# Expert attention of a two-stage transformer block: where the attention probabilities are split into float16 halves

## The edit

After the exponents of a pair, ScalarE rounds its probabilities in SBUF to float16 (`round_probs`) and GpSimd subtracts to get the low half (`split_probs`), before the turn. TensorE then turns both halves, each 8 blocks of 128x128 in float16, into the two halves of the same PSUM tile, read as float16 (`turned_half`). ScalarE and VectorE now each copy one turned half to SBUF; VectorE's copy waits for TensorE and no longer for ScalarE's.

```diff
--- before.py
+++ after.py
@@ -645,11 +645,13 @@
     t.gates = ctx.enter_context(nc.sbuf_tensor("gates", [P, 3], F32))
     t.settled = ctx.enter_context(nc.semaphore("settled"))
     t.order = ctx.enter_context(nc.sbuf_tensor("order", [P, E], F32))
+    t.ident16 = ctx.enter_context(nc.sbuf_tensor("ident16", [P, P], F16))
     with ExitStack() as inner:
         raw = inner.enter_context(nc.sbuf_tensor("gates_raw", [P, 2], F32))
         loaded = inner.enter_context(nc.semaphore("gates_loaded"))
         tanh_done = inner.enter_context(nc.semaphore("tanh_done"))
         zeroed = inner.enter_context(nc.semaphore("zeroed"))
+        drawn = inner.enter_context(nc.semaphore("drawn"))
         block = inner.enter_context(nc.Block())
 
         @block.sync
@@ -665,7 +667,9 @@
                 nc.gpsimd.memset(t.order[:, e:e + 1], float(E - e))
             pool.wait_ge(zeroed, 1)
             nc.gpsimd.affine_select(out=t.ident[:], in_=t.ident[:], compare_op=ALU.not_equal, fill=1.0, base=0,
-                                    pattern=[[-1, P]], channel_multiplier=1)
+                                    pattern=[[-1, P]], channel_multiplier=1).then_inc(drawn, 1)
+            pool.wait_ge(drawn, 1)
+            nc.gpsimd.tensor_copy(t.ident16[:], t.ident[:])
 
         @block.scalar
         def _(act):
@@ -712,6 +716,7 @@
         summed = partial[:].rearrange("p h t e d -> p (h t) e d")
         v_sb = sb("v", [P, 2, 2, 2, ST, DH], F16)
         probs = sb("probs", [P, 2, 2, ST, S])
+        probs16 = sb("probs16", [P, 2, 2, ST, S], F16)
         neg_max = sb("neg_max", [P, 2, 2 * ST])
         probsT = sb("probsT", [P, 2, 2, 2, ST, S], F16)
         headsT = sb("headsT", [P, 2, S])
@@ -728,10 +733,15 @@
         low_stored = sem("low_stored")
         mixed_read, v_summed, v_high, v_ready = sem("mixed_read"), sem("v_summed"), sem("v_high"), sem("v_ready")
         score_done, max_done, exp_done = sem("score_done"), sem("max_done"), sem("exp_done")
+        probs_rounded, probs_split = sem("probs_rounded"), sem("probs_split")
         probs_high, probs_low = sem("probs_high"), sem("probs_low")
         turned_done = sem("turned_done")
         pv_done, heads_read = sem("pv_done"), sem("heads_read")
         src_stored, headsT_stored, gateT_stored = sem("src_stored"), sem("headsT_stored"), sem("gateT_stored")
+
+        def turned_half(n, k):
+
+            return pair_ps[n][:, k * ST * S:(k + 1) * ST * S].bitcast(F16)
 
         def later(s):
 
@@ -859,9 +869,19 @@
                 v = v_sb[:, j % 2].rearrange("p k h t d -> p k (h t) d")
                 nc.gpsimd.tensor_tensor(v[:, LO], summed[:, :, 2, :], v[:, HI], ALU.subtract).then_inc(v_ready, 1)
 
+            def split_probs(i, s):
+
+                pool.wait_ge(probs_rounded, 1 if i is None else PAIRS * i + s + 2)
+                n = 0 if i is None else (s + 1) % 2
+                nc.gpsimd.tensor_tensor(probs16[:, LO].rearrange("p h t s -> p (h t s)"),
+                                        probs[:, n].rearrange("p h t s -> p (h t s)"),
+                                        probs16[:, HI].rearrange("p h t s -> p (h t s)"), ALU.subtract)\
+                    .then_inc(probs_split, 1)
+
             rstd_of(0)
             for k in range(2):
                 sum_halves(None, 0, k)
+            split_probs(None, 0)
 
             def batch(i, par, last):
                 chain.iteration(i)
@@ -873,6 +893,7 @@
                     if s == 0 and not last:
                         rstd_of(i + 1)
                     if s < PAIRS - 1 or not last:
+                        split_probs(i, s)
                         sum_halves(i, s, 1, last)
 
             every_pair_of_batches(pool, batch)
@@ -1013,9 +1034,10 @@
 
             def turned_low(i, j):
 
-                dve.wait_ge(probs_high, PAIRS * i + j + 1)
-                low_part(nc, probsT[:, j % 2, LO].rearrange("p h t s -> p (h t s)"), pair_ps[j % 2][:],
-                         probsT[:, j % 2, HI].rearrange("p h t s -> p (h t s)")).then_inc(probs_low, 1)
+                dve.wait_ge(turned_done, 2 * (PAIRS * i + j) + 2)
+                dve.wait_ge(pv_done, PAIRS * i + j + 1)
+                nc.vector.tensor_copy(probsT[:, j % 2, LO].rearrange("p h t s -> p (h t s)"), turned_half(j % 2, LO))\
+                    .then_inc(probs_low, 1)
 
             moments_of(0)
             normalise(0)
@@ -1137,11 +1159,20 @@
                 if k == 1:
                     step.then_inc(exp_done, 1)
 
+            def round_probs(i, s):
+
+                act.wait_ge(exp_done, 1 if i is None else PAIRS * i + s + 2)
+                if i is not None:
+                    act.wait_ge(turned_done, 2 * (PAIRS * i + s) + 2)
+                n = 0 if i is None else (s + 1) % 2
+                nc.scalar.copy(probs16[:, HI].rearrange("p h t s -> p (h t s)"),
+                               probs[:, n].rearrange("p h t s -> p (h t s)")).then_inc(probs_rounded, 1)
+
             def turned_high_part(i, j):
 
-                act.wait_ge(turned_done, PAIRS * i + j + 1)
+                act.wait_ge(turned_done, 2 * (PAIRS * i + j) + 1)
                 act.wait_ge(pv_done, PAIRS * i + j + 1)
-                nc.scalar.copy(probsT[:, j % 2, HI].rearrange("p h t s -> p (h t s)"), pair_ps[j % 2][:])\
+                nc.scalar.copy(probsT[:, j % 2, HI].rearrange("p h t s -> p (h t s)"), turned_half(j % 2, HI))\
                     .then_inc(probs_high, 1)
 
             def values_high(i, j):
@@ -1158,6 +1189,7 @@
             job_high(None, "qkT0+", qk_parts(0))
             for k in range(2):
                 exponent(None, PAIRS - 1, k, 0)
+            round_probs(None, 0)
             job_high(None, "qkT1+", qk_parts(1))
             read_qk(None, 3)
 
@@ -1170,6 +1202,7 @@
                     turned_high_part(i, s)
                     if more:
                         exponent(i, s, 1, par if s < PAIRS - 1 else nxt)
+                        round_probs(i, s)
                     values_high(i, s)
                     if s < PAIRS - 2 or not last:
                         job_high(i, turn_job(s), qk_parts(s), last)
@@ -1270,18 +1303,20 @@
 
             def turn_probs(i, j):
 
-                pe.wait_ge(exp_done, PAIRS * i + j + 1)
-                for k in range(2):
-                    for kt in range(ST):
-                        for qt in range(ST):
-                            at = (2 * k + kt) * S + qt * P
-                            mm = nc.tensor.transpose(pair_ps[j % 2][:, at:at + P],
-                                                     probs[:, j % 2, k, qt, kt * P:(kt + 1) * P], t.ident[:])
-                mm.then_inc(turned_done, 1)
+                for half, ready in ((HI, probs_rounded), (LO, probs_split)):
+                    pe.wait_ge(ready, PAIRS * i + j + 1)
+                    for k in range(2):
+                        for kt in range(ST):
+                            for qt in range(ST):
+                                at = (2 * k + kt) * S + qt * P
+                                mm = nc.tensor.transpose(turned_half(j % 2, half)[:, at:at + P],
+                                                         probs16[:, half, k, qt, kt * P:(kt + 1) * P], t.ident16[:])
+                    mm.then_inc(turned_done, 1)
 
             def weigh_values(i, j):
 
                 pe.wait_ge(v_ready, PAIRS * i + j + 1)
+                pe.wait_ge(probs_high, PAIRS * i + j + 1)
                 pe.wait_ge(probs_low, PAIRS * i + j + 1)
                 for kt in range(ST):
                     for n, (a, b) in enumerate(PASSES):
```

## What the kernel has to compute

```python
q = rope(einsum('bsd,hdp->bhsp', x, Wq))                 # 16 heads of 64
k = rope(einsum('bsd,hdp->bhsp', x, Wk))
gv = gate(x, Wsel_v)                                     # top 2 of 8 experts
v = einsum('bsd,bhse,hedp->bhsp', x, gv, Wv)
att = softmax(einsum('bhsp,bhtp->bhst', q, k) / sqrt(64), axis=-1)
o = einsum('bhst,bhtp->bhsp', att, v)
```

## Baseline

| | |
|---|---|
| time, median of 3 | 3206.71 us |
| profiled execution's own time | 3211.2 us |
| its span | 3209.4 us |
| TensorE (PE) busy | 2848.2 us, 89% |
| VectorE (DVE) busy | 2487.7 us, 78% |
| ScalarE (ACT) busy | 1568.8 us, 49% |
| GpSimd (POOL) busy | 1214.0 us, 38% |
| 1100 to 2200 us (expert attention): PE / DVE / ACT / POOL busy | 1013.11 / 926.74 / 513.42 / 598.47 us |
| one short pair: from its scores (1477.77 us) to the next (1486.44 us) | 8.67 us |
| 1100 to 2200 us, granted TensorE clock | 1.00 of full speed |

### Profiler output for the unedited kernel

One profiled execution on the slowest core, in us unless ns is written; L12 is line 12 of the kernel. 1 busy time (PEld: TensorE's weight loads), 2 busy tenths in 40 slices (PEclk: granted clock), 3 DMA queues, 4 the chain that ended last, 5 costly groups with the idle time before them and its releaser, 6 DMA issues. The chain is left out here.

```text
span 3209.4 us, 65205 instructions
## 1 busy us (share of the span) xinstructions
PE 2848.2 (89%) x23344; PEld 1992.8 (62%) x23344; DVE 2487.7 (78%) x4406; ACT 1568.8 (49%) x3865; POOL 1214.0 (38%) x1410
## 2 busy tenths in 40 slices
PE   5888888888789999999999999999599999999997
PEld 3666666666545555555555555555378888888886
DVE  5676767676678888888888888888398888887875
ACT  5576767676634444444444444444243434343432
POOL 2232323333335555555555555555112222222222
PEclk9999999999989999999999999999799999999998
DMA  2111111111000000000000000000797878888881
GB/s 93 38 36 38 36 38 36 38 36 39 26 30 32 31 25 30 29 33 32 26 31 32 33 32 29 32 32 19 190 223 163 204 173 203 180 199 186 188 193 47
DMA packets 94004, 249.58 MB, mean 78 GB/s; under 512 B 10176, under 2 KB 55872, under 8 KB 77376
## 3 DMA queue, kind: packets, MB, share of 16 engines
q1 hardware_dynamic: 93760, 246.39, 30.4%
HBM read 210.70 MB, written 35.65 MB: 77 GB/s over the span
## 5 line engine op out<-in xcount | busy, mean ns | idle before, releaser
L145 PE MATMUL b_shared<-expert_weights,b_srcT 128*128 128x512 f16 (+1 forms) x4032 | 923.8, 376 | 17.7 <-DVE b_mixed L997 16.3
L145 PE MATMUL c_acc<-output_weights,expert_weights 128*128 128x256 f16 x4096 | 683.7, 274 | 0.0
L145 PEld LDWEIGHTS b_shared<-expert_weights,b_srcT 128*128 128x128 f16 x4032 | 383.2, 98 | 418.0 <-issue 30.8
L145 PE MATMUL c_acc<-c_output_low,expert_weights 128*128 128x256 f16 x2048 | 561.8, 274 | 20.2 <-DVE expert_weights L1567 20.2
L1663 ACT CAST expert_weights<-c_gated 128x1024 f16<-128x1024 f32 x256 | 259.1, 1012 | 543.1 <-DVE c_gated L1560 325.2
L309 POOL TENSOR_SCALAR a_probs<-a_probs,a_inv_sum 128x256 f32<-128x256 f32 x512 | 240.4, 483 | 563.6 <-DVE a_inv_sum L366 562.1
L844 POOL TENSOR_TENSOR b_partial<-b_mixed 128x512 f32<-128x512 f32 x256 | 363.4, 1419 | 214.6 <-DVE b_mixed L997 195.2
L145 PEld LDWEIGHTS c_acc<-output_weights,expert_weights 128*128 128x128 f16 x4096 | 403.2, 98 | 50.5 <-issue 0.3
L1134 ACT ACTIVATE b_probs<-b_pair,b_neg_max 128x256 f32<-128x256 f32 x512 | 239.1, 475 | 369.9 <-DVE b_neg_max L1005 369.9
L1567 DVE TENSOR_TENSOR expert_weights<-c_gated,expert_weights 128x1024 f16<-128x1024 f32 x256 | 312.3, 1220 | 102.7 <-ACT expert_weights L1663 98.5
L1560 DVE TENSOR_TENSOR c_gated<-expert_weights,c_headsT 128x1024 f32<-128x1024 f32 x256 | 321.4, 1256 | 64.0 <-DMA expert_weights<-gateT_scratch 48.6
(11 more groups left out here) (130 smaller groups left out, 4673.7 us busy)
## 6 DMA issues: line engine op xcount, KB each, us to landing
expert_weights<-gateT_scratch SPq DMA_DIRECT2D x256, 512.0 KB, 11.8
headsT_scratch<-b_headsT SPq DMA_DIRECT2D x64, 256.0 KB, 2.4
c_headsT<-headsT_scratch SPq DMA_DIRECT2D x32, 512.0 KB, 12.0
a_raw_next<-in_b_weights SPq DMA_DIRECT2D x16, 656.0 KB, 4.0
b_raw_next<-in_c_wo SPq DMA_DIRECT2D x16, 512.0 KB, 3.6
a_x_in<-in_x SPq DMA_DIRECT2D x16, 256.0 KB, 3.5
a_ctx_raw<-in_ctxT SPq DMA_DIRECT2D x16, 256.0 KB, 3.6
a_mask<-in_mask SPq DMA_DIRECT2D x16, 256.0 KB, 2.7
```

Of the source, the lines that this page charges most:

```text
L145: mm = nc.tensor.matmul(out, lhs(a), rhs(b), start=(first and n == 0), stop=(last and n == len(PASSES) - 1))
```

## On the chip

Run time went up by 9.0%.

The kernel after takes 3496.76 us (median of four, 3490.21 to 3500.69) beside 3206.46 us before: a ratio of 1.0902, 95% interval 1.0883 to 1.092, so about 290 us slower.

The account below looks back on a forecast made before the run. The prediction took expert attention to be bound by TensorE, busy 1013 of 1100 us. Delays of 14 + 13 us, minus 10 us for a lighter VectorE, made 17 us slower: 3223 us, range 3180 to 3275.

Parts of the forecast that it names:

- VectorE's copy: In each expert-attention pair: plain copy replaces the 1.22 us low part and 0.34 us wait, perhaps 1.0 us, some 0.5 us less.
- GpSimd's new subtraction: GpSimd, each pair: 1024 columns subtracted, 2.6 us by the 1.39 us for 512.
- room on average: GpSimd in expert attention: busy 598 of 1100 us, 5.6 + 2.6 of 10.3 us a pair with the subtraction.
- the sum: Expert attention: 14 us on short pairs, 13 us on pairs already waiting, minus 10 us for lighter VectorE: 17 us slower.
- ScalarE's added cast: ScalarE, each pair: 1024 columns, 1.01 us, ahead of the value cast and the cast of turned q and k.
- 0.76 us of slack: One short pair of 8.67 us: between the low part of turned q and k and the weighing, against 1.0 us delay.
- 27 us in all: Delay terms: about 0.3 us on each of 48 short pairs, 0.8 us on each of 16 already waiting: 14 + 13.
- short pairs: Expert-attention pairs of about 8.7 us, said to be half the pairs; GpSimd has nearly no room in them.
- TensorE's turns: Expert attention: eight float32 turns take 1.04 us, sixteen float16 ones about the same, each half as long; nothing counted.
- The 10 us: Taken off the stage's time for a lighter VectorE; at best about 35 us of TensorE's idle could come back.

## Looking back

### Why the prediction was wrong

Forecast were 3223 us (3180 to 3275), 17 us slower; measured were 290 us slower. The direction was right, the size and the range were not.

- **The main cause, which the prediction lacked.** It took GpSimd's new subtraction as a matter of GpSimd's own time: 2.6 us a pair, for which it has room on average, so the sum held no term for it. That was the step that failed. The instruction takes 2.31 us, and while it runs it holds up VectorE's instructions that read SBUF through two inputs. The last step of the rotation went from a mean of 0.93 to 1.80 us, the low part of the next weights from 1.22 to 3.01 us. With the subtraction cut to 32 of 1024 columns, VectorE was busy 20.7 us less for 16 pairs (1.3 us a pair), the ratio to the kernel before fell from 1.0902 to 1.0315, and 188 of the 290 us came back. With a memset of about the same length in the subtraction's place, the ratio was 1.0405: some 159 us came back though GpSimd was as busy. With the subtraction made as four instructions, GpSimd worked longer and the kernel still gained 91 us.
- The Trainium skill, "SBUF — State Buffer", section "Who interferes with whom", states this as a rule: VectorE and GpSimd share one pair of SBUF ports as an exclusive lock, and a VectorE instruction with two SBUF inputs contends with a GpSimd one that reads SBUF, not with one that only writes. The subtraction and the memset show both halves of it: beside the one the rotation's last step took 2.50 us, in the kernel with the other 0.69 us. The trace of before had a hint: the same step took 0.69 us in three places of a batch and 1.64 us in the fourth, beside one of GpSimd's additions.
- **ScalarE's added cast: right mechanism, undersized.** The prediction put 1.0 us ahead of the cast of the turned q and k, against 0.76 us of slack, and counted 27 us in all for it. The cast took 1.04 us. Cutting it to 32 columns brought back 101 us; putting it behind ScalarE's other casts, with all work done, 135 us, of which a part may be that the subtraction started later too. The slack had been read in one pair, the fifth of a batch's eight, which grew by 1.4 us, where the second grew by 4.3, the sixth by 3.9 and the eighth by 7.6 us. For the last two the part of the cast shows with it all but cut: the sixth fell from 13.82 to 12.86 us, the eighth from 19.14 to 16.41 us.
- **GpSimd's lateness, unpriced.** The prediction said that GpSimd has nearly no room in short pairs, and put nothing into the sum for it. (Its average was a little off as well: 103 pairs in 1100 us make 5.8 of 10.7 us a pair, not 5.6 of 10.3.) Average room was no help where GpSimd first waits 3.13 us for the next batch's moments: the low half came late, and TensorE idled 3.20 us once a batch. With the memset, where the hold is gone and the lateness stays, the second pair of a batch took 14.46 us, with the subtraction cut 10.62 us.
- **The clock, unseen.** The sum priced only delays. Behind an idle gap of 3.48 us ahead of weighing the values TensorE's granted clock was 0.50 (1.2 GHz) where it had been 1.00, and the weighing took 1.49 for 0.85 us. Over two batches TensorE was busy 170.06 us at a clock of 0.93, beside 156.81 us at 1.00. That is 13.3 of the 36.7 us lost, about 106 us of the stage. It is no cause beside the others, but what their gaps set off.
- **TensorE's turns: right.** That sixteen float16 turns take the time of eight float32 ones held: 1.06 and 1.04 us. With both added instructions cut and the sixteen turns whole, the ratio is 1.0117, so they are at most a part of the remaining 38 us, which are not divided further.
- **VectorE's copy: lighter than forecast, and worth nothing seen.** Forecast were 1.0 us; it took 0.67 us, where the subtraction from the float32 tile had taken 1.22. The Trainium skill, "VectorE: DVE Perf Modes", section "Why PSUM operands drop a tier", caps an instruction with a PSUM operand at the mode 2×_1P, and at 1× for float32; the trace agrees, with 1024 float16 columns in 0.67 us. But VectorE spent the gain on waiting, 1.77 us a pair for ScalarE's cast of the turned q and k; 0.9 us of it stayed when both added instructions were all but gone. The 10 us that the sum took off for it did not show.

### What to carry to other kernels

Work that is moved to GpSimd costs VectorE as well: ask which VectorE instructions with SBUF inputs will run beside it, and for how long one GpSimd instruction lasts; several short ones hold less than one long one. Before an instruction is put into an engine's order, read the slack at its place in every kind of iteration, not in one. And where a change may open gaps in TensorE's work, look at the granted clock behind the gaps; here about a third of the loss was TensorE busy for longer at the same work.

### What the runs showed of the hardware

- A memset of GpSimd is no free pass either. VectorE's two normalising instructions (one SBUF input, SBUF output, 128x256 float32) took 2.11 us together beside the memset of 1.91 us, and 3.10 us beside the subtraction of 2.12 us. The Trainium skill, "SBUF — State Buffer", section "Who interferes with whom", counts such an instruction (tensor_scalar), in a mode that uses both ports, among those that contend with GpSimd; the trace agrees, as where the subtraction was in four parts one of them took 0.58 us by the mean and 0.40 us at the least.
- The hold seems to work both ways. GpSimd's subtraction took 2.12 to 2.58 us as one instruction; at 2.58 us it began (1496.15) while a rotation step of VectorE with two SBUF inputs was under way (1495.75 to 1496.73). In four parts one part took 0.66 us at the least, 1.66 us at the most and 0.86 us by the mean, though the work is the same.
- Eight float32 turns of 128x128 and sixteen float16 ones take TensorE the same time, 1.04 and 1.06 us.
